# Two adaLN layers on one core: split remainders by products with minus identity, maxima split on GpSimd, a third score bank, and 32-row groups in the first attention

## The chip, the cores and the metric

One NeuronCore of a Trainium2 chip. The metric is the time of the whole kernel on the device in microseconds (us), as the median of several runs.

## The reference

The input x is 8 x 256 tokens of 128 channels in fp32. Two layers follow each other, each with an attention and an FFN, and every one of the four parts has the form x = x + gate * part(layernorm(x) * (1 + scale) + shift), with gate, scale and shift from a small conditioning vector.

```python
logits = einsum('bhqd,bhkd->bhqk', q, k) + einsum('bhqd,qkd->bhqk', q, rk)      # first attention, 16 heads of 8
w = softmax(logits)
out = einsum('bhqk,bhkd->bhqd', w, v) + einsum('bhqk,qkd->bhqd', w, rv)         # relative values, distance clipped to 64
...
top_p, top_i = top_k(probs, 2)                                                  # first FFN: 8 experts, capacity 640
h = silu(g) * u ; y = einsum('ecf,edf->ecd', h, W3)
...
alpha = softmax(einsum('bqhd,bkhd->bhqk', Q, K) / sqrt(8))                      # second attention: softmax over all keys,
Y = einsum('bhqk,bkhd->bqhd', where(causal, alpha, 0), V)                       # and the causal mask after it
...
fp4_linear(silu(fp4_linear(x, w_gate)) * fp4_linear(x, w_up), w_down)           # second FFN: blocks of 16 rounded to FP4
```

## The kernel before

Five stages run one after another, each a block in which every engine has its own list of instructions and semaphores order them: setup (to about 60 us), the first attention with the routing decisions of its output (`attention_rel`, to about 529), the end of routing (`route`), the experts (`experts`, to about 682) and the second attention with its FFN (`attention_causal`, to the end).

**First attention.** A batch has 16 units. A unit holds two of the 16 query blocks (j, 16 queries each) for one half of the heads, so that 128 rows are 16 queries times 8 heads. `scores` (L485, L491) puts 2 x 256 scores per row into one of four banks, VectorE takes the row maximum (`row_max`, L756), ScalarE the exponential (L681), TensorE turns the probabilities (`turn`, L501), ScalarE copies them (L688), and `mix` (L525) multiplies them with the values. For relative values no product over a diagonal exists, so mix computes more than is needed: for each j, each half c of the keys and each half of the 128 rows, 64 columns of values of all 8 heads and 64 columns of relative values for the QT = 8 queries of that half, 128 columns in one product (far blocks, where the distance is clipped, have the 64 value columns alone). `diagonal` on VectorE then multiplies the bank with a 0/1 mask `pick` (L764, 8 + 8 groups of 8) and sums the groups (L769). TensorE's order within unit k is scores (even k), turn of unit k-2, mix of unit k-3, and at certain k the projections of the next batch and the finish and routing steps of the last one (L535 to L557); VectorE's routing steps stand at k = 11, 12, 14 and 15.

**Experts.** SP loads, for each expert, its 640 tokens and its weights W12 and W3 into one of two buffers; the first loads are issued when the block starts, tokens first (L1084 to L1087). TensorE turns the tokens (L1097), ScalarE copies them (L1140), and the gate and up products start (L1107, L1110).

**Second attention.** Scores need fp32 accuracy from bf16 products: q and k are each split into three bf16 parts (value, rest, rest of the rest), which SP sends to DRAM and back so that they lie in the 72 rows of Q9 and K9. The split of batch q is made at step 16q-25 onward: ScalarE copies q and k twice each (L1585), VectorE subtracts (`rest`, L1693), ScalarE casts (`middle_part`, L1599), VectorE subtracts again (`last_part`, L1697). Everything goes by steps g, one per head and batch (16 per batch, 128 in all, and lead-in and tail). In step g TensorE does turned_scores(g+2) (L1381, transposed scores, for the exponential), scores(g+12) (L1358, for the row maximum, into `S_bank[i % 2]`), every fourth step `mix` (L1399, L1403, in four 32-row groups), and the projections and FFN products that stand at fixed steps. VectorE's `row_max` (L1701) takes the maxima of scores(g+12), and after eight heads `max_parts` (L1710 to L1713) splits them into three bf16 parts. TensorE turns those (`max_rows`, L1370) into bank 5, ScalarE writes them eight times into Q9 (L1605), and only then may turned_scores of these heads run. The exponential is L1612; GpSimd applies the causal mask (L1521), and does the gathers of expert outputs (L1484), the gated additions to X (L1489, L1491), the reciprocal roots (L1498 to L1502), the modulation (L1507) and the result (L1515).

VectorE's list in a step is: row_max, max_parts, take_up, the moments of the next batch, rest, last_part, outputs, the moments of the FFN, and then what is due of the FP4 rounding, a list of nine dependent instructions for `hn` (256 wide) and nine for `mid` (704 wide) in fixed steps (L1735 to L1744). The step numbers stand in one place:

```python
TAKE, STATS, XN, PROJ, SPLIT = -31, -29, -27, -26, -24
M_AT = 4
OUT, FSTATS, FNORM, QIN, FFN_IN, GATED, QMID, FFN_MID, FIN = 17, 21, 22, (24, 27), 28, 32, (32, 36), 37, 39
S_bank, T_bank, O_bank, B_bank = banks[0:2], banks[2:4], banks[4], banks[5]
A_bank, F_bank = banks[6], (banks[7], banks[6])
```

## Time and profile before

| | us |
|---|---|
| median of 3 runs | 1090.17 (1086.71 to 1093.29) |
| the profiled execution | 1089.07 |
| its span, first to last instruction | 1086.8 |
| TensorE busy in the span | 780.5 (72%) |
| VectorE | 601.8 (55%) |
| ScalarE | 425.4 (39%) |
| GpSimd | 295.7 (27%) |

The profile is of one execution. PE is TensorE's matmuls and PEld its weight loads, DVE is VectorE, ACT ScalarE, POOL GpSimd, SP the engine that issues most DMAs. A busy share over the whole span is a mean over stages with different limits, so it says little; the stretches below are chosen by stage. A row of the table of stretches has the busy time of PE, PEld, DVE, ACT and POOL in this order, each with its number of rows, then the granted TensorE clock as a share of 2.4 GHz, the DMA share and GB/s. "Idle before, releaser" is the time in which an engine stood still ahead of an instruction, and what ended that. An fp32 product that isn't a transpose stands as two rows. The rows of matmuls overlap, and their ends are modelled.

### The profile page before, as it was taken

To read this page: it belongs to the slowest core of one execution; us is meant where nothing else is said; L and a number is where in the kernel's file an instruction comes from. 1 tells how busy PE (TensorE), PEld (TensorE's weight loads), DVE (VectorE), ACT (ScalarE), POOL (GpSimd) and SP (SyncE) were. 2 spreads that over 40 slices of the span, in tenths; PEclk is the share of its full clock that TensorE was granted. 3 is DMA by queue.
4 is the path that set the end of the run, shared out by engine and by line. 5 is a ranking of instruction groups with operands and counts; after the bars stand their busy time and mean duration, and the time that the engine had idled before them with its cause. 6 is when DMAs were issued, how large, how long until landed. Compare 5 with 4: busy or idle time off the path is not lost. (4 is left out here: it accounts for less than half of the span.)

```text
span 1086.8 us, 19176 instructions
## 1 busy us (share of the span) xinstructions
PE 780.5 (72%) x6685; PEld 573.4 (53%) x6685; DVE 601.8 (55%) x1356; ACT 425.4 (39%) x1110; POOL 295.7 (27%) x384
## 2 busy tenths in 40 slices
PE   2299989798989898983149999046857666667643
PEld 0178767686867686862137777024534434434332
DVE  1459565656665656772312233136676778776753
ACT  0055635364645454540022322026635545444410
POOL 0410111020202021007310000235756657544520
PEclk8589989899989999995569999557787887887875
DMA  8141101010100101001023322522222021020000
GB/s 265 43 164 9 16 7 16 8 14 8 14 9 13 9 12 10 7 6 54 17 95 106 94 71 60 102 78 78 52 66 71 4 73 52 23 64 6 6 5 5
DMA packets 111693, 49.29 MB, mean 45 GB/s; under 512 B 77335, under 2 KB 104730, under 8 KB 110874
## 3 DMA queue, kind: packets, MB, share of 16 engines
q1 hardware_dynamic: 101954, 36.01, 13.9%
q10 hardware_dynamic: 7600, 7.88, 2.1%
q0 software_dynamic: 2048, 4.20, 1.7%
q8 instruction: 56, 0.92, 0.4%
q14 instruction: 35, 0.29, 0.1%
HBM read 34.40 MB, written 13.66 MB: 44 GB/s over the span
## 5 line engine op out<-in xcount | busy, mean ns | idle before, releaser
L681 ACT ACTIVATE probs<-bank,negmax 128x256 f32<-128x256 f32 x256 | 118.6, 470 | 70.2 <-DVE negmax L756 62.2
L525 PE MATMUL bank<-VT,pT 128*64 128x128 f32 (+1 forms) x2048 | 133.5, 276 | 2.4 <-DVE om L764 2.4
L1701 DVE TENSOR_REDUCE L_negmax<-bank 128x2 f32<-128x512 f32 x128 | 87.8, 691 | 80.3 <-PE bank L1358 78.0
L1521 POOL TENSOR_TENSOR L_pT_masked<-L_pT,causal 128x256 f32<-128x256 f32 x128 | 100.3, 794 | 97.3 <-ACT L_pT L1612 96.2
L756 DVE TENSOR_REDUCE negmax<-bank 128x2 f32<-128x512 f32 x128 | 87.5, 684 | 68.4 <-PE bank L491 68.2
L525 PEld LDWEIGHTS bank<-VT,pT 128*64 128x64 f32 x2048 | 109.2, 144 | 25.6 <-issue 24.3
L688 ACT ACTIVATE pT<-bank 128x512 f32<-128x512 f32 x128 | 76.4, 597 | 97.9 <-PE bank L501 96.9
L491 PE MATMUL bank<-EK,Qr 128*128 128x128 f32 (+1 forms) x512 | 91.9, 326 | 0.0
L485 PE MATMUL bank<-keys,Qc 64*128 64x256 f32 x512 | 77.2, 423 | 19.8 <-DMA Qr<-queries_dram 15.8
L491 PEld LDWEIGHTS bank<-EK,Qr 128*128 128x128 f32 x512 | 75.9, 201 | 22.8 <-issue 22.8
L501 PE MATMUL bank<-ident,probs 128*128 128x128 f32 x512 | 83.7, 289 | 0.9 <-ACT pT L688 0.8
L769 DVE TENSOR_REDUCE o<-om 128x16 f32<-128x256 f32 x128 | 79.3, 620 | 4.4
L1612 ACT ACTIVATE L_pT<-bank 128x512 f32<-128x512 f32 x128 | 73.9, 600 | 17.7 <-PE bank L1381 17.3
L764 DVE TENSOR_TENSOR om<-bank,pick 128x256 f32<-128x256 f32 x128 | 53.9, 421 | 45.4 <-PE bank L525 41.6
L1358 PE MATMUL bank<-K,Q 96*128 96x256 bf16 x256 | 57.2, 312 | 25.6 <-DVE L_negmax L1701 14.7
L501 PEld LDWEIGHTS bank<-ident,probs 128*128 128x128 f32 x512 | 62.8, 148 | 8.2 <-issue 3.2
L1178 DVE TENSOR_TENSOR hT<-silu_gate,bank 128x320 f32<-128x320 f32 x64 | 30.6, 487 | 65.0 <-PE bank L1110 54.2
L485 PEld LDWEIGHTS bank<-keys,Qc 64*128 64x128 f32 x512 | 46.6, 196 | 31.9 <-issue 24.5
L1605 ACT ACTIVATE Q<-bank 24x2048 bf16<-24x2048 f32 x16 | 29.8, 1864 | 81.8 <-PE bank L1370 81.8
L1381 PE MATMUL bank<-Q,K 120*128 120x256 bf16 x256 | 55.8, 305 | 8.4 <-ACT L_pT L1612 6.6
L592 POOL TENSOR_TENSOR route_rstd<-route_var,half_neg 128x2 f32<-128x2 f32 x16 | 11.2, 697 | 174.5 <-DVEq L801 143.7
L1147 ACT ACTIVATE silu_gate<-bank 128x320 f32<-128x320 f32 x64 | 27.2, 437 | 64.1 <-PE bank L1107 58.5
(234 smaller groups left out, 1339.3 us busy)
## 6 DMA issues: line engine op xcount, KB each, us to landing
Q<-qk_parts_dram SPq DMA_DIRECT2D x16, 288.0 KB
K<-qk_parts_dram SPq DMA_DIRECT2D x48, 96.0 KB
Qr<-queries_dram SPq DMA_DIRECT2D x256, 4.0 KB
G<-mod_rows_dram SPq DMA_DIRECT2D x2, 2048.0 KB, 9.7
W_sb<-in_W12T SPq DMA_DIRECT2D x8, 512.0 KB, 4.5
qk_parts_dram<-qk_parts SPq DMA_DIRECT2D x8, 384.0 KB, 2.8
expert_in<-zeros ACTq DMA_DIRECT2D x8, 320.0 KB, 3.4
xe<-expert_in SPq DMA_DIRECT2D x8, 320.0 KB, 3.1
```

What stands on the lines that cost most here:

```text
L485: pe.matmul(S_bank[(u + s) % 4][:, jj * S:(jj + 1) * S], Qc[rows, j, :, :].rearrange("p q h -> p (q h)"), keys[rows, par, j // 4, :], star ...
L491: mm = pe.matmul(S_bank[(u + s) % 4][:, jj * S + lo:jj * S + hi], Qr[:, par, s, j, :, :].rearrange("p q h -> p (q h)"), EK[:, 240 - QB * j ...
L501: mm = pe.transpose(PT_bank[:, n * P:(n + 1) * P], probs[:, u % 4, jj, c * P:(c + 1) * P], ident[:])
L525: mm = pe.matmul(O_bank[u % 2][rows, jj * P:jj * P + (64 if far else P)], pT[:, u % 2, jj, c, rows], vals, start=(n == 0), stop=(n == 1), ...
L681: a = act.activation(probs[:, u % 4, jj, :], S_bank[u % 4][:, jj * S:(jj + 1) * S], ACT.Exp, bias=negmax[:, u % 4, jj:jj + 1], accum_out=s ...
L688: act.activation(pT[:, u % 2, :, :, :], PT_bank[:].rearrange("p (j c n) -> p j c n", j=2, c=2), ACT.Identity).then_inc(pT_ready, 1)
L756: dve.tensor_reduce(negmax[:, u % 4, :], S_bank[u % 4][:].rearrange("p (j n) -> p j n", j=2), AX.X, ALU.max, negate=True).then_inc(max_don ...
L769: dve.tensor_reduce(o8[:, par, s, j:j + 2, :], om[:, u % 2, :, :].rearrange("p j (g d) -> p j d g", d=DH), AX.X, ALU.add).then_inc(summed, 1)
L1358: mm = pe.matmul(S_bank[i % 2][:, c * S:(c + 1) * S], Q9[0:M_ROW, q % 3, h, c * P:(c + 1) * P], K9[0:M_ROW, q % 3, h, :], start=True, stop ...
L1521: pool.tensor_tensor(pM[:, i % 8, :, :], pT[:, i % 8, 0:4:3, :], causal[:], ALU.mult).then_inc(masked, 1)
L1612: act.activation(pT[:, i % 8, :, :].rearrange("p n d -> p (n d)"), T_bank[i % 2][:], ACT.Exp).then_inc(exp_done, 1)
L1701: dve.tensor_reduce(negmax[:, i // MG % 2, :, i % MG], S_bank[i % 2][:].rearrange("p (c n) -> p c n", c=TB), AX.X, ALU.max, negate=True).t ...
```

## The change

In the first attention `mix` works in four groups of 32 rows (NQ = 4, QT = 4): per group one product with 64 columns of values and, unless far, one with 32 columns of relative values; `diagonal` reads 8 + 4 groups. The first two experts' weights are loaded in the block before. In the second attention:

- The remainders of q and k are made by TensorE, which adds minus the bf16 part to the bank that still holds the product; ScalarE casts three times. The scale of q is put into Wq once at the start.
- GpSimd makes `max_parts`, at the start of a step; lead 13 in place of 12 and M_AT 5 in place of 4 put everything on the maxima a step earlier.
- There are three score banks, 0, 1 and 5; the turned maxima and the outputs turned back use bank 7, which is also `F_bank[0]`, with new waits between the users.
- ScalarE copies the turned maxima to SBUF first and spreads them in two halves, in two steps; turned_scores waits for each half.
- FSTATS, FNORM and the first step of QIN are one step earlier. Some semaphore increments are gone.

```diff
-QT = QB // 2
+NQ = 4
+QT = QB // NQ
+RT = P // NQ
...
-                        for half in range(2):
-                            rows = slice(64 * half, 64 * half + 64)
-                            v_at = (2 * par + c) * P + 64 * s
-                            rv_at = RV_AT + c * RV_LEN + (NJ - 1 - j) * QB * DH + 64 * (1 - half)
-                            if far:
-                                vals = VF[:, par, c, 64 * s:64 * s + 64]
-                            else:
-                                vals = bass.AP(VT, v_at, [[VT_LEN, P], [rv_at - v_at, 2], [1, 64]])
-                            mm = pe.matmul(O_bank[u % 2][rows, jj * P:jj * P + (64 if far else P)], pT[:, u % 2, jj, c, rows], vals,
-                                           start=(n == 0), stop=(n == 1), skip_group_check=True)
+                        for part in range(NQ):
+                            rows = slice(RT * part, RT * part + RT)
+                            rv_at = RV_AT + c * RV_LEN + (NJ - 1 - j) * QB * DH + QT * DH * (NQ - 1 - part)
+                            pairs = [(VF if far else V)[:, par, c, 64 * s:64 * s + 64]]
+                            if not far:
+                                pairs.append(VT[:, rv_at:rv_at + QT * DH])
+                            for vals, at in zip(pairs, (0, 64)):
+                                mm = pe.matmul(O_bank[u % 2][rows, jj * P + at:jj * P + at + (QT * DH if at else 64)],
+                                               pT[:, u % 2, jj, c, rows], vals,
+                                               start=(n == 0 and at == 0), stop=(n == 1), skip_group_check=True)
...
-                    O_bank[u % 2][:, 0:2 * P].rearrange("p (j g d) -> p j g d", j=2, d=DH),
+                    O_bank[u % 2][:, 0:2 * P].rearrange("p (j g d) -> p j g d", j=2, d=DH)[:, :, 0:HG + QT, :],
...
+        @block.sync
+        def _(sp):
+            for e in range(2):
+                load_weights(sp, t, ew, e, e)
...
-        S_bank, T_bank, O_bank, B_bank = banks[0:2], banks[2:4], banks[4], banks[5]
+        S_bank, T_bank, O_bank, B_bank = (banks[0], banks[1], banks[5]), banks[2:4], banks[4], banks[7]
+        NS = len(S_bank)
...
-        S_LEAD, T_LEAD, EXP_LEAD, MIX_LAG = 12, 2, 1, 5
+        S_LEAD, T_LEAD, EXP_LEAD, MIX_LAG = 13, 2, 1, 5
...
-        M_AT = 4
-        OUT, FSTATS, FNORM, QIN, FFN_IN, GATED, QMID, FFN_MID, FIN = 17, 21, 22, (24, 27), 28, 32, (32, 36), 37, 39
+        M_AT = 5
+        OUT, FSTATS, FNORM, QIN, FFN_IN, GATED, QMID, FFN_MID, FIN = 17, 20, 21, (23, 27), 28, 32, (32, 36), 37, 39
...
+                elif k in (2, 3):
+
+                    pe.wait_ge(part_cast, 3 * q + k - 1)
+                    pe.matmul(A_bank[:].rearrange("p (w s) -> p w s", w=2), minus_b[:], parts[:, :, k - 2, :],
+                              start=False, stop=(k == 3), skip_group_check=True).then_inc(rest_full, 1)
...
-                if i >= 2:
-                    pe.wait_ge(max_done, i - 1)
+                if i >= NS:
+                    pe.wait_ge(max_done, i - NS + 1)
...
+                elif m >= 6:
+                    pe.wait_ge(fy_ready, m // 2 - 2)
...
             def turn_back(q):
                 pe.wait_ge(oT_copied, q + 1)
-                pe.wait_ge(m_ready, min(2 * q + 3, 2 * B))
+                if q < B - 1:
+                    pe.wait_ge(m_copied, 2 * q + 3)
+                if q:
+                    pe.wait_ge(gated_done, q)
...
             def ffn_in(q):
                 pe.wait_ge(h_ready, q + 1)
+                pe.wait_ge(m_copied, min(2 * q + 5, 2 * B))
+                pe.wait_ge(read_out, q + 1)
...
+                pe.wait_ge(m_copied, min(2 * q + 6, 2 * B))
+                pe.wait_ge(read_out, min(q + 2, B))
...
+            def max_parts(m):
+
+                nm, at = negmax[:, m % 2, :, :], 3 * m
+                pool.wait_ge(max_done, MG * (m + 1))
+                if m:
+                    pool.wait_ge(m_full, m)
+                pool.tensor_copy(mparts[:, :, 0, :], nm).then_inc(mpart_step, 1)
+                pool.wait_ge(mpart_step, at + 1)
+                pool.tensor_tensor(mrest[:], nm, mparts[:, :, 0, :], ALU.subtract).then_inc(mpart_step, 1)
+                pool.wait_ge(mpart_step, at + 2)
+                pool.tensor_copy(mparts[:, :, 1, :], mrest[:]).then_inc(mpart_step, 1)
+                pool.wait_ge(mpart_step, at + 3)
+                pool.tensor_tensor(mparts[:, :, 2, :], mrest[:], mparts[:, :, 1, :], ALU.subtract).then_inc(mparts_ready, 1)
...
             for g in STEPS:
+                if (g + M_AT + 1) % MG == 0 and 0 <= (g + M_AT + 1) // MG < 2 * B:
+                    max_parts((g + M_AT + 1) // MG)
...
+            def spread_rows(m, half):
+                at = m % 2 * MG + half * 4
+                act.activation(Q9[M_ROW:, m // 2 % 3, at:at + 4, :], M[:].unsqueeze(1).broadcast_to([3 * MG, 4, S]),
+                               ACT.Identity).then_inc(m_ready, 1)
```

## Rows read from the trace of the kernel before

**Rows 1.** Table of stretches: start:end, length; engines' busy time (x rows); TensorE clock; DMA.

```profile
190.00:250.00 60.00, 53.50 (x507) 43.05 (x505) 34.53 (x82) 29.30 (x92) 7.91 (x10) 0.94 0.10 11
...
850.00:900.00 50.00, 29.91 (x285) 18.25 (x284) 39.24 (x82) 21.08 (x43) 30.89 (x39) 0.80 0.15 40
...
1050.00:1087.00 37.00, 15.05 (x46) 10.11 (x46) 14.22 (x31) 3.92 (x13) 3.95 (x7) 0.50 0.02 7
```

**Rows 2.** Groups by line and form, whole run: times, mean ns; idle before, releaser.

```profile
L525 PE MATMUL bank<-VT,pT 128*64 128x128 f32 x1536 | 125.5, 289 | 2.4 <-DVE om L764 2.4
...
L769 DVE TENSOR_REDUCE o<-om 128x16 f32<-128x256 f32 x128 | 79.3, 620 | 4.4
...
L764 DVE TENSOR_TENSOR om<-bank,pick 128x256 f32<-128x256 f32 x128 | 53.9, 421 | 45.4 <-PE bank L525 41.6 <-DVE route_var L739 0.9 <-issue 0.7
```

**Rows 3.** TensorE in time order, then line L525's rows: ns min/median/max.

```profile
255.36 1.09 PE L525 MATMUL bank<-VT,pT 128*64 128x128 f32 x16
...
L525 PE MATMUL bank<-VT,pT x28: 272/273/323, 251.7 to 256.0; 128*64 128x128 f32 x28
```

**Rows 4.** Waits of TensorE, 81 to 490 us: total, times, longest.

```profile
PE bank L552 <- DVE XN L820: 25.5, 7, 4.6
```

**Rows 5.** Line L1399, 847.30 to 847.58 us: ns min/median/max, first and last start.

```profile
L1399 PE MATMUL bank<-L_pT_masked,L_V x4: 297/297/297, 847.3 to 847.3; 128*32 128x128 f32 x4
...
L1399 PE MATMUL bank<-L_pT,L_V x4: 272/272/273, 847.6 to 847.6; 128*32 128x128 f32 x4
...
L1399 PEld LDWEIGHTS bank<-L_pT_masked,L_V x8: 106/108/109, 847.3 to 847.4; 128*32 128x32 f32 x8
```

**Rows 6.** Time order, experts' start: start, us, engine, line, idle before.

```profile
555.32 0.77 ACT L1140 ACTIVATE xeT<-bank 128x512 f32<-128x512 f32 x2 [22.66 <-PE bank L1097]
...
558.49 1.43 PE L1107 MATMUL bank<-xeT,W_sb 128*128 128x320 f32 x2 [3.21 <-DMA W_sb<-in_W3T]
```

**Rows 7.** Table of stretches, one batch of the second attention each (columns as in rows 1).

```profile
844.08:886.28 42.20, 28.01 (x270) 17.42 (x270) 31.76 (x66) 19.81 (x41) 25.75 (x33) 0.80 0.17 47
...
1005.50:1039.58 34.08, 22.41 (x234) 13.31 (x234) 20.49 (x41) 13.67 (x28) 16.86 (x24) 0.85 0.02 5
```

**Rows 8.** Waits, 844 to 928 us: total, times, longest.

```profile
DVE L_negmax L1701 <- PE bank L1358: 22.1, 12, 5.1
...
PE bank L1370 <- DVE L_max_parts L1713: 15.4, 4, 4.2
```

**Rows 9.** Chain of waits in one batch: start, us, what.

```profile
856.26 0.54 DVE L_max_parts L1710
...
868.72 0.96 DVE qk L1693
...
873.27 0.90 DVE qk_parts L1697
...
876.12 0.57 DVE L_max_parts L1710
...
877.14 0.78 DVE L_max_parts L1713
```

**Rows 10.** TensorE in time order: the second half of mix, twice.

```profile
847.99 1.05 PE L1403 MATMUL bank<-L_pT,ones_in 128*32 128x256 f32 x16
...
860.03 1.93 PE L1403 MATMUL bank<-L_pT,ones_in 128*32 128x256 f32 x16
```

**Rows 11.** GpSimd's groups, 868.7 to 878.6 us, then line L1499's rows.

```profile
L1521 POOL TENSOR_TENSOR L_pT_masked<-L_pT,causal 128x256 f32<-128x256 f32 x5 | 4.6, 910 | 0.2
L1484 POOL DMA_INDIRECT Y<-expert_out,slot x4 | 4.0, 1000 | 0.6 <-issue 0.6
...
L1499 POOL TENSOR_TENSOR ffn_shift<-ffn_mv,L_neg_one x8: 187/188/195, 779.1 to 1053.0; 128x2 f32<-128x2 f32 x8
```

**Rows 12.** ScalarE's spread of the maxima; VectorE's first step of the split.

```profile
L1605 ACT ACTIVATE Q<-bank 24x2048 bf16<-24x2048 f32 x16 | 29.8, 1864 | 81.8 <-PE bank L1370 81.8
...
L1710 DVE CAST L_max_parts<-L_negmax x16: 174/528/560, 733.9 to 1016.9; 128x16 bf16<-128x16 f32 x16
```

More of the change, by code:

```diff
@@ L1462, in _ @@
                     max_rows((g + M_AT) // MG)
-                for k in range(3):
+                for k in range(5):
                     if on(g, PROJ + k):
@@ L1726, in outputs, with rounding @@
                 a.then_inc(read_out, 1)
-            def rounding(x, n, ready):
+            def rounding(x, n, ready, before, count):
                 x = x[:].rearrange("p c n -> p (c n)")
@@ L1734, in rounding, with amplitude @@
                 am, qi, sz, st = amax[:, 0:nb], qinv[:, 0:nb], size[:, 0:n], step[:, 0:n]
-                yield lambda: own.link(dve.tensor_reduce(am, blocks(x), AX.X, ALU.max, apply_absolute_value=True))
+                def amplitude():
+                    if count:
+                        dve.wait_ge(before, count)
+                    own.link(dve.tensor_reduce(am, blocks(x), AX.X, ALU.max, apply_absolute_value=True))
+                yield amplitude
                 yield lambda: own.link(dve.tensor_scalar(am, am, 1.0 / 6.0, 1e-12, ALU.mult, ALU.max))
```

144 lines of the change are left out of this document (67 added, 77 removed).

## The prediction

> **What bounds the kernel now.** I read the table of stretches first, because the kernel is a row of stages with different limits. In the first attention TensorE is busy 53.5 of 60 us, at 0.94 of its full clock, VectorE 34.5 us; in the second VectorE is busy 39.2 of 50 us, TensorE 29.9 us at 0.80; at the end nothing is busy for half the time [rows 1]. So the first attention is TensorE's, and a matmul saved there is time saved. The second belongs to no engine alone: its waits say that VectorE waits for scores (22.1 us in two batches) and TensorE for the split maxima (15.4 us) [rows 8]. There I follow the chain of waits, which says whose work ends last at each place. The last stretch is one batch's chain of dependent steps, about 30 us; the change leaves it alone.
>
> **First attention, PV products.** The program has 1024 products in L525, 768 near (128 columns, values and relative values side by side) and 256 far (64 columns). The near ones stand as 1536 rows [rows 2], so each fp32 product is two rows. A unit of 16 rows takes 1.09 us, the last row's own 0.27 us in it: (1.09 - 0.27) / 7.5 gives 0.109 us for each two rows, one per 64-row group [rows 3]. A near set (one j, one c) is 4 rows, 0.218 us; there are 1536 / 4 = 384 of them. After the change each of four groups gets a 64-column and a 32-column product, so 4 rows of its own and 16 in the set. What do four groups cost together? The second attention's L1399 works in 32-row groups: four rows start at 847.3, and the rows of the third wave of four at 847.6 [rows 5], again 0.11 us per wave: four at once, for the price of two. That is 0.85 ns a column: 55 ns for a 64-column row, 27 ns for a 32-column one. The weights of a 32-column load set a floor: eight loads, two per group, start inside 0.07 us, so 30 ns or a little more each [rows 5]. I take 32 ns for the short rows: 2 x 55 + 2 x 32 = 174 ns a set, 44 ns less, and 384 x 0.044 = 16.9 us. Far sets stay at 0.11 us (64 columns, two waves). If all rows started one behind the other, a set would cost 4 x 174 = 0.70 us; at best nothing but columns, 0.164 us.
>
> TensorE doesn't own all of that stage: in seven batches it waits 25.5 us in L552 for XN [rows 4], VectorE's routing chain in units 10 to 14. There only VectorE's gain counts. L764 reads 192 instead of 256 elements and L769 sums 24 instead of 32 terms: three quarters of 421 and 620 ns would be 316 and 465, with a fixed part left I take 355 and 485, 0.2 us a unit [rows 2]. Over a batch: 11 units x 0.132 (16.9 / 128) + 5 units x 0.2 = 2.45 us, and with the waits in seven of eight, **-17 us** for the stage (bounds of this part -20 and, if only VectorE's part came, -8). What is late next is VectorE's row maximum, which has a third of the stage free [rows 1].
>
> **Experts.** Transposed inputs are ready at 555.32 + 0.77 = 556.1, the first product starts at 558.49 after waiting 3.21 us for W3 [rows 6]. With the first two experts' weights sent from the routing block, when the queues are quiet, that becomes about 556.2: **-2.3 us**. SP's order afterwards is the same: the loads now stand ahead of the tokens and land while routing still scatters rows.
>
> **Second attention, the steps on the chain.** One batch is 42.2 us (844.08 to 886.28), VectorE busy 31.8, GpSimd 25.8, TensorE 28.0 [rows 7]. Of the chain in it, these pieces go: the first remainder 0.96 us and the last part 0.90 us [rows 9], now two bf16 products and a cast, on TensorE and ScalarE, which both have room (28.0 and 19.8 of 42.2 us); the even batch-half's split of the maxima, 876.12 to 877.91, 1.79 us; the odd one, 1.04 us from 856.26 [rows 9]. Together 4.69 us. Against that:
> - The split moves to GpSimd. The nearest row is a 128x2 tensor_tensor of 0.19 us [rows 11], the far one the 128x256 mask at 0.91; 16 elements are near the first: 0.22 us, with the link to the next 0.34, so 1.4 us for four, where VectorE took 1.15. Bounds: 0.9 us, and 3.1 if its steps grow beside VectorE as L1710 does beside GpSimd, from 174 ns at best to 528 at the median [rows 12]: 4 x (0.66 + 0.12). TensorE's max_rows comes one step earlier (M_AT 5, lead 13) and the split starts behind the row maximum, beside other VectorE work, so the latency is covered.
> - What stands behind the new wait on GpSimd: in step 2 of each batch the mask, then y1 and X, then the attention's share of X; VectorE's moments wait for these (`taken`, `added`). From the last maximum I count 1.4 + 0.73 + 0.72 + 1.25 = 4.1 us until `taken`, and VectorE gets there after about 3.1 us, hence a new stall of 1.1 us. In steps 9 to 12 GpSimd gathers: four gathers and five masks fill 8.6 of 9.9 us [rows 11]; 1.4 us more fits before mix needs mask 11, just.
> - The FFN's moments (0.47 + 0.25 + 0.17, with links 1.05 us) move from step 21 to 20, ahead of the last rounding product, so onto VectorE's chain: +1.05.
> - ScalarE: one 1.86 us spread [rows 12] becomes a copy and two halves, some 0.35 + 2 x 1.0 us, not on the chain; +1 us busy in 42.
> - Bank 7 is now shared by the maxima, the turned-back outputs and the FFN. Each new wait (turn_back for `gated_done`, ffn_in and ffn_mid for `m_copied` and `read_out`) is for something one step or more older in program order; I cost them at nothing. Their cover is that step, 2.3 us; if it is gone each costs its step's VectorE item, about 1 us a batch.
>
> That leaves 4.69 - 1.1 - 1.05 = 2.5 us, and 0.1 from the wait for the copies. One part more: TensorE's mix ran at 1.2 GHz, not 2.4, where TensorE had been idle before it (L1403 1.93 us against 1.05 [rows 10]). With shorter idles ahead of it I give half of the 1.2 us of one mix per batch, 0.6; the third bank, which lets TensorE run three scores ahead, gets 0.1, since max_rows draws it back every eight steps. So 3.3 us a batch: four full batches 13.2, the first 64 us (737 to 801) 4.9, the last two, which have no remainders left (34.1 us [rows 7]), 1.2 each. **-20.5 us** (bounds -38, all chain pieces and both mixes at full clock, and +3, the wait for GpSimd and bank 7 both uncovered).
>
> **The sum.** 17 + 2.3 + 20.5 = 39.8 off the profiled execution's 1089.07 us (span 1086.8 and 2.3 around it): 1049.3. The median of the runs shown is 1090.17, 1.1 above that execution, within their spread.
>
> **Where a rule speaks against it.** The rows show four groups starting together [rows 5], but with products of different groups next to each other in the program. The new loop puts two products of the same group next to each other. Here the Trainium skill (TensorE: Matmul & The Clock Gate, "The mechanism") has a rule: matmuls start and end in program order, only weight loads are pulled ahead. Rows 5 speak against it in part, since each product there is two rows of one group and four groups still start at once; how much further ahead the engine reaches no row shows. By that rule the result is the first rival's.
>
> For the split on GpSimd, L1710 shows that small steps of the two engines lengthen each other [rows 12]. The Trainium skill (SBUF — State Buffer, "Who interferes with whom") says that the two share a port pair that one of them holds for a whole instruction, and the other stands still. By it each of the four steps could wait for a whole VectorE operation, which is how the second rival would come about; the row agrees as far as a least value of 174 and a median of 528 ns can.
>
> **Rivals.**
> (1) Group order in TensorE, the slower one. Place: L525's new loop. If a group can hold only two waiting rows while the next group is served, each part holds up the following one until its second row starts: 30 + 55 ns and dispatch, 90 ns, 4 x 90 = 0.36 us a set. That is 384 x 0.142 = +54.5 us, less 2.1 us a batch hidden in the XN wait: +40 for the stage, total 1089 + 40 - 2.3 - 20.5 = **1106**. It decides from about 0.27 us a set. For it: the same group's rows stand four deep. Against it: rows 5. Wholly in a line (0.70 us), +177 us, about **1240**.
> (2) GpSimd takes back the second attention: split at 2 to 3 us, masks late for mix, the stall 2 us more a batch: the stage gains 3 instead of 20.5, total **1067**. For it: 8.6 of 9.9 us busy; against: idle of 16 us a batch elsewhere.
> (3) The clock stays full through both mixes and TensorE's idles close: stage -35, total **1035**.
>
> **Chances.** Forecast 0.57, rival 1 as priced 0.14, in a line 0.03, rival 2 0.18, rival 3 0.08. Half a per cent, 5.5 us, is about what a measurement of this kernel can tell from no change. The likeliest case alone spans 1034 to 1064. The range takes in rivals 2 and 3 with their tails: 1026 to 1086, leaving rival 1 out. Faster 0.80, same 0.05, slower 0.15.
>
> **What would show it.** L525 with some 7000 rows and the stage from 81 to 490 us shorter by 17; if a unit's L525 takes more than 1.1 us, rival 1. L769 near 485 ns. First L1107 right behind the inputs' copy. L1693 and L1697 gone, two TensorE rows a batch in their place, the batch at 39 us; VectorE waiting for GpSimd in the moments about 1 us a batch; the split on GpSimd at 1.4 us, if over 2, rival 2. A clock over 0.85 in the second attention speaks for rival 3. The prediction is wrong first of all if short rows of one group don't overlap with the other groups'.

## The result, and the profile after

The changed kernel takes 1084.6 us (median; 1078.3 to 1087.9), the kernel before in the same runs 1091.0: a ratio of 0.994, 95% interval 0.992 to 0.995. It is faster, by 6.4 us (0.6%) where 39.8 were forecast; the time lies inside the range, near its upper end. The profiled execution has a span of 1081.7 us, 5.1 less than before. Where these 5.1 us come from is best read by landmarks: the experts' first product starts 3.0 us earlier, the first FFN gate is read 5.7 us earlier (795.4 against 801.1), the fifth only 2.0 (965.9 against 967.9), the last 5.1 (1060.6 against 1065.7). So two of the three parts moved little: the first attention by less than 1 us, and the full batches of the second one lost what its start had won.

How far one execution can be trusted differs by stage, as the profiles of the kernels below show. The first attention's code is the same in seven of them, and there the experts' first product starts at 546.2 to 554.9 us (here 555.5), so the less than 1 us belongs to this pair of executions, the others come earlier by up to 9 us. From that product to the first gate these kernels take 237.7 to 245.0 us, so the 2.7 us by which that stretch is shorter here are no gain that can be told. The four full batches are steady: 166.8 us before and 166.7 in `b_warm_xn`, whose second attention is the same; 170.5 us after and 169.8 to 170.7 in the five others with after's second attention. There the change costs 3.7 us.

The table of stretches of the changed kernel; the last three are batches of the second attention, gate to gate:

```profile
190.00:250.00 60.00, 52.13 (x1188) 42.63 (x1182) 31.71 (x81) 29.02 (x91) 7.93 (x10) 0.89 0.11 13
850.00:900.00 50.00, 35.28 (x322) 22.16 (x323) 32.56 (x70) 24.70 (x48) 34.48 (x51) 0.76 0.14 41
838.60:880.60 42.00, 29.96 (x272) 19.20 (x272) 26.21 (x56) 21.12 (x43) 26.76 (x41) 0.80 0.15 44
880.60:923.90 43.30, 30.55 (x272) 19.33 (x272) 26.37 (x56) 21.13 (x43) 26.75 (x41) 0.80 0.19 50
1003.10:1033.90 30.80, 20.68 (x232) 12.53 (x232) 18.78 (x36) 14.31 (x30) 19.74 (x28) 0.89 0.02 5
```

Against [rows 1], the first attention's stretch shows VectorE relieved (31.7 us instead of 34.5) and TensorE by 1.4 us, but the granted clock is 0.89 instead of 0.94. In 850 to 900 us TensorE is busy 35.3 us instead of 29.9, at 0.76 instead of 0.80, and VectorE 32.6 instead of 39.2. A batch is 42.0 or 43.3 us [rows 7: 42.2], though VectorE has 5.5 us less to do in it. Only the stretch without new batches got shorter, 30.8 instead of 34.1.

Groups by line and form, and one unit and the experts' start in time order (start, length, idle before):

```profile
L528 PE MATMUL bank<-VT,pT 128*32 128x64 f32 x4096 | 118.9, 231 | 1.5 <-DVE om L768 1.2
...
L528 PE MATMUL bank<-VT,pT 128*32 128x32 f32 x3072 | 94.3, 197 | 0.1
...
L773 DVE TENSOR_REDUCE o<-om 128x16 f32<-128x192 f32 x128 | 64.4, 503 | 4.4
...
L768 DVE TENSOR_TENSOR om<-bank,pick 128x192 f32<-128x192 f32 x128 | 45.4, 354 | 50.5 <-PE bank L528 46.7 <-issue 0.7 <-DVE route_var L743 0.6
```

```profile
255.51 1.00 PE L528 MATMUL bank<-VT,pT 128*32 128x64 f32 x64
...
554.56 0.77 ACT L1157 ACTIVATE xeT<-bank 128x512 f32<-128x512 f32 x2 [22.22 <-PE bank L1115]
...
555.46 1.43 PE L1125 MATMUL bank<-xeT,W_sb 128*128 128x320 f32 x2 [0.93 <-ACT xeT L1157]
```

L768 and L773 are the 354 and 503 ns where I took 355 and 485 [rows 2]. A near unit is 1.00 us where it was 1.09 [rows 3]. The experts' first product no longer waits for weights: it starts 0.1 us after the inputs' copy has ended, and that copy 0.76 us earlier than in [rows 6]; the weights are worth the other 2.3 us.

Waits in two batches (838 to 924 us: total, times, longest), and TensorE's wait for XN, 81 to 490 us:

```profile
DVE L_negmax L1752 <- PE bank L1382: 32.6, 14, 5.7
...
PE bank L1396 <- POOL L_max_parts L1568: 8.8, 4, 3.5
...
DVE L_stats L1735 <- POOL X L1524: 2.8, 2, 1.4
...
PE bank L556 <- DVE XN L824: 24.5, 7, 4.4
```

The wait for the split maxima went from 15.4 to 8.8 us [rows 8], the one for scores went up from 22.1 to 32.6: VectorE got ahead, and now waits for TensorE. What TensorE does instead is in the order of time of one batch, first of the changed kernel, then of the kernel before at the same place:

```profile
847.65 0.20 POOL L1562 CAST L_max_parts<-L_negmax 128x16 bf16<-128x16 f32 x1 [6.61 <-DVE L_negmax L1752]
...
848.49 0.39 POOL L1568 TENSOR_TENSOR L_max_parts<-L_max_rest,L_max_parts 128x16 bf16<-128x16 f32 x1
...
848.93 0.28 PE L1396 MATMUL bank<-ident_bf,L_max_parts 128*24 128x128 bf16 x2 [3.52 <-POOL L_max_parts L1568]
...
855.60 0.47 DVE L1735 BATCH_NORM_STATS2 ffn_stats<-X 128x6 f32<-128x128 f32 x2
...
856.47 0.89 DVE L1789 TENSOR_TENSOR ffn_mid<-ffn_size,ffn_amax 128x704 f32<-128x704 f32 x1
...
857.41 1.54 PE L1474 MATMUL bank<-ident,ffn_mid 128*128 128x128 f32 x6 [1.78 <-DVE ffn_mid L1789]
...
859.27 0.88 ACT L1617 ACTIVATE hn<-X,ffn_shift,ffn_rstd 128x128 f32<-128x128 f32 x2 [0.95 <-POOL ffn_shift L1535]
...
860.05 0.36 ACT L1693 ACTIVATE mT<-bank 128x256 f32<-128x256 f32 x1
...
861.06 0.69 PE L1356 MATMUL bank<-ident,L_xn 128*128 128x128 f32 x2 [1.26 <-ACT mT L1694]
...
861.54 2.77 PE L1481 MATMUL bank<-WdT,mT 128*128 128x128 f32 x12
```

```profile
857.47 0.39 PE L1370 MATMUL bank<-ident_bf,L_max_parts 128*24 128x128 bf16 x2 [3.42 <-DVE L_max_parts L1713]
...
862.06 1.22 PE L1441 MATMUL bank<-ident,ffn_mid 128*128 128x128 f32 x6
...
863.32 0.38 ACT L1638 ACTIVATE mT<-bank 128x256 f32<-128x256 f32 x1 [1.83 <-PE bank L1441]
...
864.36 0.44 PE L1337 MATMUL bank<-ident,L_xn 128*128 128x128 f32 x2 [0.63 <-ACT mT L1639]
...
864.63 1.50 PE L1448 MATMUL bank<-WdT,mT 128*128 128x128 f32 x12
...
865.30 0.87 ACT L1568 ACTIVATE hn<-X,ffn_shift,ffn_rstd 128x128 f32<-128x128 f32 x2
```

The split on GpSimd takes 1.2 us, and TensorE's max_rows comes 3.1 us earlier in the batch (848.93 is 10.3 us after the gate's read at 838.60; before, 857.47 is 13.4 us after 844.08). Then it turns. VectorE does the FFN's moments (855.60 to 856.5) and only then the product that TensorE waits for (856.47). ScalarE has the norm `hn` ahead of the copies `mT`; the norm waits for GpSimd's shift, ends at 860.1, and the copies start only then, though their transposes have been done for 1.1 us. From L1474 to L1481 it takes 4.1 us; in the kernel before L1441 to L1448 took 2.6, with `hn` behind `mT`. The products in it run at 1.2 GHz: the granted clock is 0.50 from 857.4 to 865.0 us, and L1481's 12 products take 2.77 us where L1448's took 1.50. Of the 3.1 us, 0.2 are left at the end of the batch (42.0 against 42.2).

### The profile page after: what moved, and what is told of

Its sections match the earlier page's. It is cut to its first block and busy times, and to the rows that moved or that the text cites. A ratio compares the mean times of both kernels' runs of the same rounds, so it can differ in the third digit from the quotient of the medians.

```text
span 1081.7 us, 29461 instructions
## 1 busy us (share of the span) xinstructions
PE 784.3 (73%) x11821; PEld 579.7 (54%) x11821; DVE 543.7 (50%) x1276; ACT 437.1 (40%) x1128; POOL 309.9 (29%) x448
## 5 line engine op out<-in xcount | busy, mean ns | idle before, releaser
L1752 DVE TENSOR_REDUCE L_negmax<-bank 128x2 f32<-128x512 f32 x128 | 87.9, 691 | 104.9 <-PE bank L1382 103.5
L528 PE MATMUL bank<-VT,pT 128*32 128x64 f32 (+1 forms) x7168 | 122.8, 216 | 1.5 <-DVE om L768 1.2
L528 PEld LDWEIGHTS bank<-VT,pT 128*32 128x32 f32 x7168 | 105.0, 112 | 25.1 <-issue 23.8
L489 PE MATMUL bank<-keys,Qc 64*128 64x256 f32 x512 | 79.9, 434 | 23.7 <-DMA Qr<-queries_dram 15.8
L1667 ACT ACTIVATE L_pT<-bank 128x512 f32<-128x512 f32 x128 | 73.7, 596 | 14.4 <-PE bank L1407 13.8
L768 DVE TENSOR_TENSOR om<-bank,pick 128x192 f32<-128x192 f32 x128 | 45.4, 354 | 50.5 <-PE bank L528 46.7
L773 DVE TENSOR_REDUCE o<-om 128x16 f32<-128x192 f32 x128 | 64.4, 503 | 4.4
L685 ACT ACTIVATION_READ_ACCUMULATOR probs<-bank,negmax 128x1 f32 x256 | 51.4, 201 | 0.0
```

Source lines behind the costliest of these rows:

```text
L489: pe.matmul(S_bank[(u + s) % 4][:, jj * S:(jj + 1) * S], Qc[rows, j, :, :].rearrange("p q h -> p (q h)"), keys[rows, par, j // 4, :], star ...
L528: mm = pe.matmul(O_bank[u % 2][rows, jj * P + at:jj * P + at + (QT * DH if at else 64)], pT[:, u % 2, jj, c, rows], vals, start=(n == 0 an ...
L685: a = act.activation(probs[:, u % 4, jj, :], S_bank[u % 4][:, jj * S:(jj + 1) * S], ACT.Exp, bias=negmax[:, u % 4, jj:jj + 1], accum_out=s ...
L773: dve.tensor_reduce(o8[:, par, s, j:j + 2, :], om[:, u % 2, :, :].rearrange("p j (g d) -> p j d g", d=DH), AX.X, ALU.add).then_inc(summed, 1)
L1667: act.activation(pT[:, i % 8, :, :].rearrange("p n d -> p (n d)"), T_bank[i % 2][:], ACT.Exp).then_inc(exp_done, 1)
L1752: dve.tensor_reduce(negmax[:, i // MG % 2, :, i % MG], S_bank[i % NS][:].rearrange("p (c n) -> p c n", c=TB), AX.X, ALU.max, negate=True). ...
```

## The experiments

Each was timed in five rounds against the kernel before on the same chip. "After" means the changed kernel. The kernels come from four such sets on three chips: `a_moments_late`, `a_split_dve`, `a_pv64` and `a_pv_across` (the kernel before at 1091.1 there); `a_stats_early`, `a_behind`, `a_warm_xn` and `a_both` (1089.4); `a_all`, `a_all_warm`, `b_warm_xn` and `a_pv64_warm` (1090.0); the other four (1090.5). After has rounds of its own (1091.0). Between two sets, medians are shifted by up to 1.7 us, and the ratios are the safer comparison. The clock is the profiled execution's.

| kernel | edit on | median us (range) | ratio to before (95%) | clock |
|---|---|---|---|---|
| after | the change | 1084.6 (1078.3 to 1087.9) | 0.994 (0.992 to 0.995) | 0.825 |
| a_moments_late | after | 1071.6 (1065.8 to 1072.9) | 0.982 (0.979 to 0.985) | 0.830 |
| a_stats_early | after | 1075.2 (1070.6 to 1077.8) | 0.987 (0.985 to 0.989) | 0.830 |
| a_act_behind | after | 1076.2 (1069.4 to 1085.1) | 0.986 (0.984 to 0.988) | 0.822 |
| a_behind | after | 1068.8 (1065.8 to 1075.6) | 0.983 (0.980 to 0.986) | 0.832 |
| a_split_dve | after | 1083.5 (1082.2 to 1085.2) | 0.994 (0.992 to 0.996) | 0.828 |
| a_behind_split_dve | a_behind | 1073.5 (1069.1 to 1074.7) | 0.984 (0.981 to 0.986) | 0.836 |
| a_behind_2banks | a_behind | 1071.1 (1069.6 to 1075.0) | 0.983 (0.980 to 0.985) | 0.831 |
| a_pv64 | after | 1088.1 (1082.6 to 1090.3) | 0.997 (0.995 to 0.999) | 0.833 |
| a_pv_across | after | 1083.7 (1081.4 to 1085.4) | 0.994 (0.991 to 0.996) | 0.817 |
| a_warm_xn | a_pv_across | 1062.2 (1057.6 to 1064.0) | 0.975 (0.973 to 0.977) | 0.847 |
| b_warm_xn | before | 1077.1 (1074.4 to 1079.2) | 0.988 (0.985 to 0.990) | 0.849 |
| a_pv64_warm | a_pv64 | 1073.7 (1071.6 to 1078.5) | 0.984 (0.981 to 0.987) | 0.845 |
| a_warm_inorder | after | 1068.0 (1066.0 to 1069.7) | 0.979 (0.977 to 0.981) | 0.846 |
| a_both | a_moments_late, a_pv_across | 1068.9 (1066.5 to 1071.6) | 0.982 (0.980 to 0.984) | 0.813 |
| a_all | a_behind, a_warm_xn | 1048.2 (1044.3 to 1048.8) | 0.961 (0.959 to 0.964) | 0.851 |
| a_all_warm | a_all | 1048.8 (1043.7 to 1053.2) | 0.962 (0.959 to 0.966) | 0.864 |

### The FFN's moments

`a_moments_late`: after, with the old steps.

```diff
-OUT, FSTATS, FNORM, QIN, ... = 17, 20, 21, (23, 27), ...
+OUT, FSTATS, FNORM, QIN, ... = 17, 21, 22, (24, 27), ...
```

> The changed kernel with the FFN's moments, its norm and its rounding at the steps they had before (21, 22, 24 to 27 instead of 20, 21, 23 to 27). Theory K (VectorE's moments stand 1.05 us ahead of the product that TensorE waits for, and ScalarE's norm 1.3 us ahead of the copies of the transposed rows; the 10 us behind run at half clock): 2 to 3 us a batch less in four to six batches, 1070 to 1077. Rival L (the batch is held by something else, the split on GpSimd or the products with minus identity): within 2 us of 1084.6.

1071.6 us, 13.0 below after. The four full batches are 40.0, 36.7, 40.6 and 39.2 us, 39.1 in the mean (after: 42.6). Theory K holds, with 3.5 us a batch where it said 2 to 3; a step's shift of three items cost more than the whole change brought.

`a_stats_early`: the same with `20, 22, (24, 27)`.

> The changed kernel with VectorE's moments of the FFN left one step earlier (20), but ScalarE's norm, and the rounding behind it, at their old steps (22, 24 to 27). Theory P (VectorE's 1.05 us ahead of the product that TensorE waits for is the smaller part, ScalarE's norm ahead of the copies of the transposed rows the larger): 4 to 6 us above the 1071.6 of the kernel with both at their old steps, 1075 to 1078. Rival Q (VectorE's share is all of it): 1082 to 1085. Rival R (ScalarE's is all of it): 1070 to 1073.

1075.2, in theory P's range: by the medians VectorE's place alone costs 3.6 us, by the ratios of the two sets (0.987 and 0.982) 5.2.

`a_act_behind`: after, ScalarE's norm behind the copies of its step.

```diff
-                if on(g, FNORM):
-                    normed(due(g, FNORM), hn, ...)
                 ...
                 if on(g, FFN_MID):
                     ffn_mid(due(g, FFN_MID))
+                if on(g, FNORM):
+                    normed(due(g, FNORM), hn, ...)
```

> The changed kernel with ScalarE's norm for the FFN behind the copies of the transposed rows of its step, VectorE's moments still ahead of the last rounding product. The two measured so far, both at their old steps 1071.6 and VectorE's alone early 1075.2, leave 3.6 us to VectorE's place and 9.4 to the rest. Theory P (the rest is ScalarE's queue): 1072 to 1077. Rival Z (it is the earlier rounding and GpSimd's work that comes with it): 1081 or more.

1076.2, 8.4 below after, though its runs spread from 1069 to 1085. With all of the steps left as changed, turning round two items of one queue brings over half of the gap by the medians: theory P again, Z is out.

`a_behind`: that, and VectorE's moments behind the rounding of their step.

```diff
+                while quant and quant[0][0] <= g:
+                    quant.pop(0)[1]()
                 if on(g, FSTATS):
                     ...
-                while quant and quant[0][0] <= g:
-                    quant.pop(0)[1]()
```

> The changed kernel with the moments and the norm still in steps 20 and 21, but each behind its step's other work: VectorE's moments behind the last product of the rounding, ScalarE's norm behind the copies of the transposed rows. Theory K (it is their place in the queue that costs, not the step): within 3 us of 1071.6. Rival S (work one step earlier costs wherever it stands in it, through GpSimd or through the batch's other chain): 1080 or more.

1068.8, 15.8 below after. The place in the queue costs, not the step. The order of time and two batches:

```profile
844.82 1.54 PE L1474 MATMUL bank<-ident,ffn_mid 128*128 128x128 f32 x6 [0.90 <-DVE ffn_mid L1789]
...
846.40 0.38 ACT L1693 ACTIVATE mT<-bank 128x256 f32<-128x256 f32 x1 [0.33 <-PE bank L1474]
...
847.26 0.88 ACT L1617 ACTIVATE hn<-X,ffn_shift,ffn_rstd 128x128 f32<-128x128 f32 x2
...
847.92 2.77 PE L1481 MATMUL bank<-WdT,mT 128*128 128x128 f32 x12
```

```profile
789.70:826.90 37.20, 26.52 (x272) 16.39 (x272) 27.09 (x55) 21.00 (x43) 26.15 (x41) 0.91 0.18 51
826.90:867.80 40.90, 30.73 (x272) 19.39 (x272) 26.59 (x55) 21.12 (x43) 26.16 (x41) 0.79 0.20 54
```

The copies follow their transposes, `hn` stands behind them, and from L1474 to L1481 it is 3.1 us, though TensorE is at half clock here too. A batch that the chip ran at a clock of 0.91 took 37.2 us, one at 0.79 took 40.9; whether the clock is the cause is taken up under "Together".

The four full batches in one line each, from the first gate's read to the fifth's, of before, after, `a_stats_early`, `a_act_behind`, `a_moments_late` and `a_behind`:

```profile
801.00:967.80 166.80, 110.66 (x1080) 68.98 (x1080) 124.81 (x257) 79.23 (x161) 98.58 (x128) 0.82 0.17 47
795.40:965.90 170.50, 120.98 (x1088) 77.09 (x1088) 105.02 (x218) 84.48 (x169) 103.07 (x160) 0.80 0.16 46
792.80:956.70 163.90, 119.46 (x1088) 75.50 (x1088) 104.39 (x218) 84.51 (x169) 102.52 (x160) 0.81 0.18 50
799.50:964.20 164.70, 120.35 (x1088) 75.75 (x1088) 105.38 (x218) 84.17 (x169) 102.66 (x160) 0.80 0.17 47
792.50:949.00 156.50, 116.33 (x1088) 72.56 (x1088) 105.39 (x218) 84.26 (x169) 100.40 (x160) 0.83 0.19 52
789.70:946.00 156.30, 115.70 (x1088) 72.09 (x1088) 106.72 (x217) 84.06 (x169) 100.72 (x160) 0.83 0.17 49
```

Here the two halves weigh about the same: ScalarE's place is 6.6 or 5.8 us (170.5 less 163.9 or 164.7), VectorE's 7.4 or 8.4 (163.9 less 156.5, 164.7 less 156.3). So P has the kind right, both queues count, but in the full batches VectorE's share is not the smaller one. Behind the fifth gate the early moments help: up to the eighth it is 94.7 us after, 96.9 in `a_moments_late` and 98.1 in `a_behind`.

### The split of the maxima and the third score bank

`a_split_dve`: `max_parts` is a function of VectorE again, behind the row maximum of the same step; `a_behind_split_dve`: the same edit on `a_behind`.

> The changed kernel with the split of the maxima on VectorE again, right behind the row maximum of the same step, all else as changed. Theory K: GpSimd's split is not what takes the gain away, it takes 1.3 us a group where VectorE took 1.1 to 1.8: the time is the same or up to 8 us longer (1084 to 1092). Rival M (the second attention is given back by GpSimd, masks and sums late behind the split): 10 us or more shorter, 1075 or less.

> The kernel with moments and norm behind their step's other work, with the split of the maxima on VectorE. Theory AC (once the moments are off the chain, the split's 1.1 to 1.8 us on VectorE, twice a batch, count again, as I had them in the sum): 5 to 12 us above its 1068.8. Rival AD (GpSimd's hand-over costs what it saves): within 2 us.

In the changed kernel the split's place makes no difference that can be told (1083.5 against 1084.6); the four full batches are even 2.5 us shorter with the split on VectorE (168.0 against 170.5). That the 32.6 us of waits for scores in two batches hide VectorE's part is argued, not shown. Where the moments are out of the way the medians are 4.7 us apart (1073.5 against 1068.8), just under the range of theory AC; but they come from two sets, the ranges overlap, and the ratios are 0.984 and 0.983. The four full batches decide for the split on GpSimd, 160.9 us without it against the 156.3 of `a_behind`, 4.6 us:

```profile
792.80:953.70 160.90, 115.20 (x1088) 71.17 (x1088) 118.93 (x250) 84.18 (x169) 92.88 (x128) 0.82 0.17 48
792.90:949.80 156.90, 116.28 (x1088) 72.19 (x1088) 106.72 (x217) 83.92 (x169) 100.74 (x160) 0.83 0.18 50
```

The second line is `a_behind_2banks`, below. The second rival's mechanism, GpSimd taking the gain back, is out at the size it was priced at: 2.5 us in `a_split_dve`'s batches where rival M asked for 10 or more, and none in `a_behind_split_dve`.

`a_behind_2banks`: `S_bank` = (banks[0], banks[1]) on `a_behind`.

> The kernel with moments and norm behind their step's other work, with two banks for the scores instead of three. Theory AE (max_rows draws TensorE back every eight steps, the third bank brings 0.1 us a batch as in the sum): within 2 us of 1068.8. Rival AF (the third bank lets VectorE run through where TensorE waits for ScalarE, and is worth more than the sum gave it): 3 us or more above.

1071.1, 2.3 us more, but inside the spread of the two sets of runs (1065.8 to 1075.6 and 1069.6 to 1075.0), and the ratios are both 0.983. The four full batches are 156.9 us against 156.3. So no worth of the third bank can be told from noise, which is what theory AE says.

### The first attention

`a_pv64`: after, with the first attention as before.

```diff
-NQ = 4
+NQ = 2
-                        for part in range(NQ):
-                            ... two products a group of 32 rows
+                        for half in range(2):
+                            ... one product a group of 64 rows
```

> The changed kernel with the first attention's PV products in 64-row groups again (and VectorE's two operations behind them full width again); weights early and second attention stay as changed. Theory G (a near unit costs 0.93 instead of 1.02 us, but TensorE then stands longer in front of XN and the clock falls to half for longer, 65 instead of 51 us of the stage): time within 2 us of the changed kernel's 1084.6, half-clock time of the stage back near 51 us. Rival H (the 32-row groups bring what they save, some 8 to 10 us, and the stage's equal length was chance): 1092 to 1095.

1088.1: the 32-row groups bring 3.4 us by the medians, between the two theories, and not much more than the noise (ratios 0.995 to 0.999 against 0.992 to 0.995). The granted clock from 90 to 470 us is back at 0.95, as theory G said. Its reason isn't: TensorE doesn't stand longer in front of XN in the changed kernel (24.5 us, 25.5 before).

`a_pv_across`: the loops over the parts and over the two products change places.

```diff
-                        for part in range(NQ):
-                            for vals, at in zip(pairs, (0, 64)):
+                        for at in ((0,) if far else (0, 64)):
+                            for part in range(NQ):
```

> The changed kernel with the PV products of one set in the other order: first the four groups' 64-column products, then the four groups' 32-column ones, so that two products next to each other never have the same group. Theory I (one row starts every 13 ns whatever its group, 16 rows a near set make 0.21 us): a near unit stays at 0.97 to 1.00 us and the time within 2 us. Rival J (two products of one group one behind the other hold the next group up): a near unit falls to 0.85 to 0.90 us, near to what was predicted, and the time by 3 to 8 us.

```profile
251.74 0.91 PE L527 MATMUL bank<-VT,pT 128*32 128x64 f32 x64
```

The unit falls to 0.91 us, so theory J is right on it and I is wrong: 13 ns a row is no floor, and products of one group side by side cost 0.09 us a unit. The time falls by 1.0 us only, inside the noise. Where the rest goes is in one stretch of the first attention, the same for five kernels: before, after, `a_behind` (whose first attention is after's), `a_pv_across` and `b_warm_xn` (below):

```profile
90.00:470.00 380.00, 350.24 (x3366) 282.70 (x3360) 241.16 (x566) 192.56 (x605) 49.39 (x61) 0.95 0.10 11
```

```profile
90.00:470.00 380.00, 347.71 (x7836) 283.92 (x7834) 220.92 (x564) 192.69 (x604) 49.51 (x61) 0.92 0.10 12
```

```profile
90.00:470.00 380.00, 347.70 (x8045) 284.25 (x8034) 228.91 (x588) 195.89 (x615) 50.85 (x63) 0.96 0.11 13
```

```profile
90.00:470.00 380.00, 343.85 (x7911) 278.32 (x7904) 224.75 (x575) 192.71 (x610) 50.09 (x62) 0.91 0.11 12
```

```profile
90.00:470.00 380.00, 367.34 (x3652) 299.22 (x3652) 252.41 (x598) 197.31 (x620) 50.81 (x63) 0.99 0.10 11
```

From before to after and `a_pv_across`, TensorE's busy time falls by 2.5 and 6.4 us, and the granted clock with it: 0.95, 0.92, 0.91. As there are two levels only, 2 x (1 - mean) x 380 is the time at 1.2 GHz: some 38, 61 and 68 us. The clock also differs between executions of one code: 0.92 to 0.96 in the eight kernels that have after's first attention. Of these the one at 0.96, `a_behind`, starts the experts' first product earliest, at 546.2 us, the one at 0.92, after, latest, at 555.5: the stage's length goes with the clock where nothing else differs. Where the time at 1.2 GHz begins shows in after's stretches on both sides of one such wait (the last line is its end, in time order):

```profile
250.00:265.00 15.00, 11.59 (x312) 9.41 (x311) 11.58 (x35) 5.58 (x18) 2.09 (x3) 1.00 0.11 12
265.10:275.10 10.00, 9.95 (x178) 8.13 (x178) 5.00 (x15) 4.80 (x16) 2.05 (x2) 0.66 0.01 2
...
265.15 0.44 PE L556 MATMUL bank<-ident,stage 128*128 128x128 f32 x2 [3.30 <-DVE XN L824]
```

Ahead of the wait the clock is full, behind it half for seven of ten microseconds.

### Holding the clock

`a_warm_xn`: work that nobody reads, put into the wait. `y_gated` says that the bank has been read.

```diff
                 if k == 2:
-                    pe.wait_ge(r_ready, b + 1)
                     pe.wait_ge(r_read, b + 2)
+                    pe.wait_ge(y_gated, b + 2)
+                    for _ in range(28):
+                        pe.transpose(A_bank[:, 0:P], ident[:], ident[:])
+                    pe.wait_ge(r_ready, b + 1)
```

> The kernel with PV products across the groups, and 28 transposes of the identity, whose result nobody reads, into the bank that the routing's transposes write next, ahead of TensorE's wait for XN in each of the first attention's batches: 3.1 us of work where TensorE stands still for 3.6. Theory T (the stage's gain is given back to the clock: 78 us of it at half clock behind these waits): the half-clock time of the stage falls below 30 us and the stage gets 5 to 12 us shorter, total 1072 to 1079. Rival U (what follows the wait is held by VectorE, the clock is a bystander): within 2 us of 1083.7.

1062.2, 21.4 below the kernel without it, nearly twice the upper end of theory T. The granted clock from 90 to 470 us is 0.99. The wait for XN is 2.6 us in seven instead of 25.0:

```profile
PE bank L558 <- DVE XN L826: 2.6, 7, 1.3
```

`b_warm_xn`, the same lines in the kernel before, `a_pv64_warm`, in after with 64-row groups, and `a_warm_inorder`, in after as it is.

> The kernel before the change with nothing but the 28 transposes ahead of the wait for XN. Theory T: the kernel before lost to the clock behind the same waits (51 us at half clock in the stage): half-clock time below 25 us, total 10 to 16 us below its 1091. Rival Y (only the kernel with shorter products gains by it, since there TensorE waits longer): 1086 to 1091.

> The changed kernel with the PV products in 64-row groups and the 28 transposes ahead of the wait for XN. Theory W (once the clock is held, the stage is TensorE's and VectorE's as I counted it, and the shorter PV products show: a near unit 0.19 us, a far one 0.11 us shorter, 11 units a batch, VectorE's 0.2 us in the others): 12 to 18 us above the 1062.2 of the same kernel with products across 32-row groups. Rival X (the 32-row groups bring the 4 us that they bring without the transposes): 1064 to 1068.

> The changed kernel as it is, products of one group side by side, with the 28 transposes ahead of the wait for XN. Across the groups the same kernel took 1062.2, with 64-row groups 1073.7. Theory AA (a near unit 0.09 us longer than across the groups, a far one 0.08, in 11 units of a batch that TensorE bounds, eight batches: 7 us): 1067 to 1070, so that the order is over half of what the 32-row groups can bring. Rival AB (without the clock's swings VectorE sets the stage and the order costs nothing): 1062 to 1064.

1077.1 (12.9 below the kernel before, clock 0.99 in the stretch above), 1073.7 and 1068.0. All three theories hold in kind. With the clock held, 64-row groups, 32-row groups in order and across stand at 1073.7, 1068.0 and 1062.2: 5.7 us for the groups and 5.7 more for the order (5.8 and 4.7 by the ratios), 11.4 together, where without the transposes the same three stood at 1088.1, 1084.6 and 1083.7. W's 12 to 18 us were a little high. The edit also puts the wait for XN behind two others, which have to be passed in any case; no kernel has the moved waits alone, so that the transposes do it through the clock rests on the stretch's clock of 0.99 and on the transposes being the only work that was added.

### Together

`a_both`: `a_moments_late` and `a_pv_across`.

> The changed kernel with both edits, the FFN's moments at their old steps and the PV products across the groups. If the two add up as alone (13.0 and 1.0 us): 1070 to 1071. Theory N (what the first attention gains is handed on only in part, since the start of the second attention waits for something that does not move with it): no better than 1070. Rival O (the earlier start is kept once the batches are no longer held by the moved moments): 1066 to 1068.

1068.9, 2.8 below `a_moments_late`, between N and O; but the ratio to the kernel before is 0.982 in both, so no gain of the order can be told here.

`a_all`: `a_pv_across`, `a_behind` and `a_warm_xn` in one.

> The changed kernel with three edits: PV products across the groups, moments and norm behind their step's other work, 28 transposes of the identity ahead of the wait for XN. If the stages add up (15.8 for the moments, 21.4 for the transposes, 1.0 for the order, off 1084.6): 1046 to 1050. Theory N (an earlier start of the second attention is in part lost in its first batches): 1050 to 1056.

1048.2 us, a ratio of 0.961 (0.959 to 0.964): the fastest version measured, 36 us below after, and the three add up.

`a_all_warm`: 24 transposes also ahead of `max_rows` of each second group, into bank 6, behind a wait for `gated_done`.

> The kernel before this one with 24 more transposes of the identity (2.6 us at full clock) ahead of TensorE's wait for the maxima of each second group, where it stands still for 3.5 us; six places. Theory T (the clock is lost in these waits and paid for behind them, in mix, the rounded rows and the projections): 1 to 2 us a batch less, the batches near 37 us as those with a clock of 0.91: 6 to 12 us below the kernel before this one. Rival V (what stands behind is held by ScalarE's maxima and VectorE, TensorE's speed is cover): within 2 us of it, at a higher clock.

1048.8, the same. The four full batches of each, `a_all` first:

```profile
768.30:924.60 156.30, 116.20 (x1088) 72.30 (x1088) 106.23 (x218) 84.19 (x169) 100.79 (x160) 0.81 0.19 52
769.60:925.60 156.00, 120.31 (x1184) 80.23 (x1184) 106.68 (x217) 83.99 (x169) 100.75 (x160) 0.89 0.18 50
```

The clock is higher (0.89 against 0.81) and the batches together are as long (156.0 against 156.3 us). Rival V: in the second attention TensorE's level at this place is cover, in the first one it sets the stage. That single batches are shorter at a higher clock is then no sign that the clock makes them so. What holds a batch at 37 to 40 us now was not tried further.

## Why the prediction missed

**First attention, -17 forecast, 3.4 measured.** Three things failed. The set: I costed 174 ns from four groups that start together, and noted that the program order speaks against it. A near unit is 63 row starts and the last row's own 0.2 us: (1.00 - 0.20) x 16 / 63 = 0.203 us a set, across the groups (0.91 - 0.20) x 16 / 63 = 0.180, before 0.219. So the columns' price was right for the order that L1399 has and wrong for the order in the diff; the order of the groups, the first rival's place, costs 0.203 - 0.180 = 0.023 us a set, where the rival had 0.36 - 0.174. The rule behind that rival is that matmuls start and end in program order (the Trainium skill, TensorE: Matmul & The Clock Gate, "The mechanism"). Of the price that the prediction read from it, the runs show these 0.09 us a unit, no more. The second failure weighs more: I left the clock out of this stage, because [rows 1] shows 0.94, and gave every nanosecond of a shorter unit to the time. But behind each wait for XN TensorE runs at 1.2 GHz for a while, and for longer in total as the units get shorter, some 38, 61 and 68 us, though the waits themselves stay as long (25.5, 24.5 and 25.0 us). Why it stays down longer no run shows; that it costs the time is shown by the transposes. I had seen the wait [rows 4] and priced it as time in which a gain doesn't count; what it does to the products behind it I had at nothing. The Trainium skill (TensorE: Matmul & The Clock Gate, "HAM oscillation — how this bites in real kernels") describes bursts of products that start at the lower level after each wait. The trace agrees: 1.00 ahead of one such wait, 0.66 in the ten microseconds behind it. The third is the size: with the clock held, groups and order are worth 11.4 us, not 17.

**Experts, -2.3.** Measured as worked out: 2.3 of the 3.0 us by which L1125 starts earlier.

**Second attention, -20.5 forecast, about 2 in the profile** (5.1 less the 3.0 from ahead of it) and less than 1 by the runs: `a_pv64`, with the first attention as before, is 3.1 us below the kernel before, and 2.3 of these are the experts'. The split's 1.2 us (1.4 forecast) and VectorE's stall for `taken` (1.4 us a time, 1.1 forecast) came nearly as costed, and no wait on bank 7 shows. The step that failed is the third bullet: the moments "onto VectorE's chain: +1.05". They cost 13.0 to 15.8 us in all, 14 in the four full batches, 3.5 in each instead of 1.05. VectorE's half of the move, the one I priced, is 1.9 to 2.1 us a batch by the traces (7.4 to 8.4 in four), twice my price; why, no run shows. ScalarE's half, 1.5 to 1.7 us a batch, I hadn't followed at all: `hn` moved with it, ahead of `mT` in the same step, with its own wait for GpSimd, and TensorE stands behind `mT`. I had asked what is queued behind a waiting instruction on GpSimd and not on ScalarE. With that undone, a batch is 39.1 us, the figure I gave with the +1.05 in it; so the removed pieces were overpriced too: 43.0 to 40.2 before, 41.7 in the mean, less 39.1 is 2.6 us a batch, where the sum without the move says 3.3 + 1.05 = 4.35. The half-clock term (0.6 us a batch for mix) didn't come: L1429 takes 1.93 us after as L1403 did. Of what is left the split on GpSimd is worth 4.6 us in four batches; for the third bank nothing can be told from noise.

**The rivals.** None of the five cases that were given a chance came about. Of (1) an eighth of the price did, of (2) at most 2.5 us in four batches: GpSimd was the suspect, and the places of two items in VectorE's and ScalarE's queues did it. (3) no; the clock mattered most where I hadn't looked. That `a_all` ends at 1048.2, where the forecast was 1049, confirms nothing: it has the clock's 21 us in it, which the sum never had.

## What to carry to other kernels

When an item moves a step, list what stands behind it in every queue that it is moved on, and what that item itself waits for; two items turned round in ScalarE's program were worth 8.4 us here, more than the 6.4 of the whole change. Where TensorE stands in front of a wait that it can't shorten, making its work ahead of the wait faster may give nothing; read the granted clock behind the wait, and try cheap products into a free bank there before tuning the rest. Independent products for different column groups belong side by side in the program, those of one group apart.

## What the runs showed of the hardware

- The clock's share: 28 transposes in each wait for XN took 12.9 us off the kernel before, 14.4 off the changed one with 64-row groups, 16.7 off the changed one as it is and 21.4 off the one with the shortest units, so the loss grew as the PV products got shorter, with waits for XN of the same length.
- A higher clock is not a shorter time by itself: four batches of the second attention took 156.3 us at 0.81 (`a_all`) and 156.0 at 0.89 (`a_all_warm`).
- Order within column groups: 64 rows of 32-column weights took 1.00 us with two products of a group side by side and 0.91 us alternating over four groups.
- GpSimd's four steps on 128x16 take 0.20 to 0.22 us at the median, 1.2 us with their links, and the lengthening that VectorE's L1710 shows beside GpSimd [rows 12] exists on this side too, but smaller: the steps that run beside VectorE's L1785, L1787 or L1788 take 0.31 to 0.40 us, those beside its row maximum (L1752) keep their 0.20 or 0.22.
